# Order of the expert pipeline in an attention and mixture-of-experts kernel: output product before gate-up, four constant products instead of seven, first write into each sum as a plain scatter

## The diff under test

Three things. On TensorE the output product of expert s-3 goes ahead of the gate-up of expert s-1, behind the transposes of step s; on VectorE the scaling of that output likewise goes ahead of the hidden rows of expert s-1. ScalarE's order is unchanged. The constant products before the experts go from seven to four. The first addition into each of the four sums becomes a plain indirect write (the sums hold zeros then).

```diff
--- before.py
+++ after.py
@@ -530,12 +530,14 @@
             def add_expert(e):
                 a, j = sum_of(e), e % GRP
                 pool.wait_ge(v_ye, e + 1)
+                where = bass.IndirectOffsetOnAxis(ap=meta[:, j, 2:3].bitcast(U32), axis=0)
                 if adds_before(e, a):
                     pool.wait_ge(added[a], 16 * adds_before(e, a))
-                pool.indirect_dma_start(
-                    sums[a], bass.IndirectOffsetOnAxis(ap=meta[:, j, 2:3].bitcast(U32), axis=0),
-                    ye[:, j % NACC, :], None, bounds_check=ACCROWS - 1, oob_is_err=True,
-                    compute_op=ALU.add).then_inc(added[a], 16)
+                    pool.indirect_dma_start(sums[a], where, ye[:, j % NACC, :], None, bounds_check=ACCROWS - 1,
+                                            oob_is_err=True, compute_op=ALU.add).then_inc(added[a], 16)
+                else:
+                    pool.indirect_dma_start(sums[a], where, ye[:, j % NACC, :], None, bounds_check=ACCROWS - 1,
+                                            oob_is_err=True).then_inc(added[a], 16)
 
             for e in range(E):
                 add_expert(e)
@@ -961,7 +963,7 @@
 
             pe.wait_ge(v_slot, TPB * B)
             pe.wait_ge(g_scat, 16 * K * B * TPB)
-            keep_warm(7)
+            keep_warm(4)
             pe.wait_ge(g_rcol, HC)
             pe.wait_ge(s_ew, 16 * 3 * EARLY // GRP)
 
@@ -974,6 +976,13 @@
                     for k in range(HC):
                         last = nc.tensor.transpose(bank[j % 2][:, k * CAP:(k + 1) * CAP], xe[:, j, k * P:(k + 1) * P], ident)
                     last.then_inc(p_xeT, 1)
+                if not (first and j < 3):
+                    q = (j - 3) % GRP
+                    pe.wait_ge(a_hidT, s - 2)
+                    if not (first and j < 5):
+                        pe.wait_ge(v_ye, s - 4)
+                    mm(bank[6 + q % 2][:, 0:H], hidT[:, q % 2, :], expert_w[0:I, s - 3, HC * (GU + 1):EW],
+                       start=True, stop=True).then_inc(p_ye, 1)
                 if not (first and j < 1) and not (last_ and j > 0):
                     q = (j - 1) % GRP
                     pe.wait_ge(a_xeT, s)
@@ -990,13 +999,6 @@
                     if not (first and j < 4):
                         pe.wait_ge(a_hidT, s - 3)
                     nc.tensor.transpose(bank[4 + q % 2][0:I, 0:CAP], hid[:, q % 2, :], ident).then_inc(p_hidT, 1)
-                if not (first and j < 3):
-                    q = (j - 3) % GRP
-                    pe.wait_ge(a_hidT, s - 2)
-                    if not (first and j < 5):
-                        pe.wait_ge(v_ye, s - 4)
-                    mm(bank[6 + q % 2][:, 0:H], hidT[:, q % 2, :], expert_w[0:I, s - 3, HC * (GU + 1):EW],
-                       start=True, stop=True).then_inc(p_ye, 1)
 
             for j in range(GRP):
                 expert_steps(0, j, True, False)
@@ -1287,6 +1289,15 @@
 
                         dve.wait_ge(added[j % NACC], 16 * (2 * i - 1 + j // NACC))
                     V.tensor_copy(meta[:, j, 0:3], xe[:, j, H:H + 3]).then_inc(v_meta, 1)
+                if not (first and j < 3):
+                    q = (j - 3) % GRP
+                    dve.wait_ge(p_ye, s - 2)
+                    dve.wait_ge(a_w, s - 2)
+                    if not (first and j < 3 + NACC):
+
+                        dve.wait_ge(added[q % NACC], 16 * (2 * i + (-1 if j < 3 else (j - 3) // NACC)))
+                    V.tensor_scalar(ye[:, q % NACC, :], bank[6 + q % 2][:, 0:H], gatew[:, q:q + 1], meta[:, q, 1:2],
+                                    ALU.mult, ALU.mult).then_inc(v_ye, 1)
                 if not (first and j < 1) and not (last_ and j > 0):
                     q = (j - 1) % GRP
                     gu = bank[2 + q % 2]
@@ -1297,15 +1308,6 @@
                     link(V.scalar_tensor_tensor(hid0[:, q % 2, :], tanhg[:, q % 2, :], 1.0, gu[:, 0:I], ALU.add, ALU.mult))
                     V.scalar_tensor_tensor(hid[:, q % 2, :], hid0[:, q % 2, :], 0.5, gu[:, I:GU],
                                            ALU.mult, ALU.mult).then_inc(v_hid, 1)
-                if not (first and j < 3):
-                    q = (j - 3) % GRP
-                    dve.wait_ge(p_ye, s - 2)
-                    dve.wait_ge(a_w, s - 2)
-                    if not (first and j < 3 + NACC):
-
-                        dve.wait_ge(added[q % NACC], 16 * (2 * i + (-1 if j < 3 else (j - 3) // NACC)))
-                    V.tensor_scalar(ye[:, q % NACC, :], bank[6 + q % 2][:, 0:H], gatew[:, q:q + 1], meta[:, q, 1:2],
-                                    ALU.mult, ALU.mult).then_inc(v_ye, 1)
 
             clear()
             for j in range(GRP):
```

## What the kernel has to compute

```python
x = x + ga * attention(layernorm(x) * (1 + ca) + sa)
h = layernorm(x) * (1 + cb) + sb              # 1024 tokens x 256
topw, topi = top_k(softmax(h @ router_weight.T), 8)
xe = zeros(64, 128, 256).at[expert, pos].set(h repeated 8 times, mode='drop')
g, u = split(einsum('ech,ehf->ecf', xe, gate_up_proj), 2)
ye = einsum('eci,eih->ech', silu(g) * u, down_proj)
y = sum over the 8 picks of ye[expert, pos] * topw
x = x + gb * y
```

## Where the time went without the edit

| | before |
|---|---|
| median of 3 runs | 353.84 us (352.54 to 354.34) |
| the profiled execution's own time | 353.32 us |
| its span in the trace | 351.5 us |
| TensorE clock granted, mean | 0.896 |
| busy share: PE, DVE, ACT, POOL | 77%, 59%, 40%, 50% |
| experts, first constant product to last addition's issue | 199.46 to 328.65 us |

### Profiler output for the unedited kernel

The page is one execution under the profiler, slowest core; times in us unless marked ns, Lnnn a source line. Parts: engine busy times, 40 slices in busy tenths (PEclk is TensorE's granted clock), DMA queues, the critical chain, the costliest instruction groups (busy, mean ns, idle before and its releaser), DMA issues.

```text
span 351.5 us, 6793 instructions
## 1 busy us (share of the span) xinstructions
PE 269.5 (77%) x1825; PEld 181.4 (52%) x1825; DVE 207.6 (59%) x602; ACT 141.5 (40%) x408; POOL 176.0 (50%) x167
## 2 busy tenths in 40 slices
PE   8797999999999989797730397988899898993000
PEld 4344567566655665464310185777677676771000
DVE  2638888798679947921650044664665565554086
ACT  3117158416731772163220054655555455551000
POOL 3700000003555254646667416888888888888300
PEclk9599999999999999999655599999999999998555
DMA  4960299999999922212229599999999999856983
GB/s 139 349 220 3 44 314 333 340 386 324 277 280 270 254 86 73 80 47 91 91 90 269 175 264 270 240 213 230 229 214 229 195 154 133 131 71 76 247 275 120
DMA packets 67550, 68.78 MB, mean 196 GB/s; under 512 B 5489, under 2 KB 64166, under 8 KB 67528
## 3 DMA queue, kind: packets, MB, share of 16 engines
q1 hardware_dynamic: 55240, 52.09, 51.2%
q0 software_dynamic: 12288, 16.42, 25.0%
HBM read 37.77 MB, written 31.21 MB: 196 GB/s over the span
## 4 chain that ended last, share of the span: by engine, by line
PE 35%; DMA 23%; issue 15%; DVE 13%; ACT 7%; POOL 5%; SPq 1%; DVEq 0%; POOLq 0%; ACTq 0%
DMA sum<-stage 19%; PE bank L757 7%; POOL slot_rows L518 4%; PE bank L716 4%; PE bank L817 3%; PE bank L833 3%; PE bank L831 2%; ACT kz L601 2%; DVE arena L1323 2%; DMA arena<-sum 2%; DVE stage L1307 2%; PE bank L828 2%; ACT arena L582 2%; PE bank L863 2%; PE bank L790 2%
## 5 line engine op out<-in xcount | busy, mean ns | idle before, releaser
L535 POOL DMA_INDIRECT sum<-stage x64 | 98.8, 1543 | 30.1 <-DVE stage L1307 14.6
L518 POOL DMA_INDIRECT slot_rows<-stage x48 | 47.7, 994 | 34.8 <-issue 13.3
L1307 DVE TENSOR_SCALAR stage<-bank,stage 128x256 f32<-128x256 f32 x64 | 34.7, 543 | 42.5 <-DMA sum<-stage 35.8
L984 PE MATMUL bank<-arena,stage 128*128 (+1 forms) x256 | 53.0, 329 | 0.2 <-ACT stage L682 0.2
L716 PE MATMUL bank<-onesb 128*128 128x512 bf16 x105 | 34.0, 470 | 17.7 <-DMA slot_rows<-rows,slot_idx 16.6
L998 PE MATMUL bank<-arena,stage 96*128 (+1 forms) x128 | 41.9, 408 | 1.2 <-DVE stage L1307 1.2
L682 ACT ACTIVATE stage<-bank 128x256 f32<-128x256 f32 x64 | 24.5, 384 | 42.2 <-PE bank L975 31.9
L984 PEld LDWEIGHTS bank<-arena,stage 128*128 128x128 f32 x256 | 40.3, 190 | 1.2 <-ACT stage L682 0.4
L506 POOL COPY stage<-slot_idx 128x16 uint32<-128x16 uint32 x3 | 0.6, 198 | 73.0 <-DMA sum<-zero_row 65.0
L1110 DVE TENSOR_REDUCE rmax<-bank 128x2 f32<-128x512 f32 (+1 forms) x48 | 30.1, 682 | 3.6 <-PE bank L790 2.3
L992 PE MATMUL bank<-cst,stage 128*96 128x128 f32 x64 | 18.8, 294 | 13.0 <-DVE stage L1298 9.8
(11 more groups left out here) (142 smaller groups left out, 469.3 us busy)
## 6 DMA issues: line engine op xcount, KB each, us to landing
slot_rows<-zero_row SPq DMA_DIRECT2D x8, 1040.0 KB, 13.5
stage<-slot_rows SPq DMA_DIRECT2D x64, 130.0 KB
arena<-in_gate_up SPq DMA_DIRECT2D x10, 768.0 KB
sum<-zero_row SPq DMA_DIRECT2D x4, 1152.0 KB, 12.4
arena<-in_gate_up SPq DMA_DIRECT2D x24, 192.0 KB
arena<-sum SPq DMA_DIRECT2D x16, 256.0 KB, 6.1
arena<-in_down SPq DMA_DIRECT2D x5, 768.0 KB
arena<-in_down SPq DMA_DIRECT2D x12, 192.0 KB
```

The source lines that it names most:

```text
L518: pool.indirect_dma_start(slot_rows, bass.IndirectOffsetOnAxis(ap=idx[:, t, k:k + 1], axis=0), src[:, t, :], None, bounds_check=SLOTS - 1, ...
L535: pool.indirect_dma_start(sums[a], bass.IndirectOffsetOnAxis(ap=meta[:, j, 2:3].bitcast(U32), axis=0), ye[:, j % NACC, :], None, bounds_ch ...
L984: last = mm(bank[2 + q % 2][:, 0:GU + 1], xeT[:, q % 2, k * CAP:(k + 1) * CAP], expert_w[:, s - 1, k * (GU + 1):(k + 1) * (GU + 1)], start ...
L1307: V.tensor_scalar(ye[:, q % NACC, :], bank[6 + q % 2][:, 0:H], gatew[:, q:q + 1], meta[:, q, 1:2], ALU.mult, ALU.mult).then_inc(v_ye, 1)
```

## Expected

GpSimd's 1.85 us an expert bounded the stage; a 1.95 us ring replaces it, +4.8 us, less 1.4 for the start is +3.4, plus 2 for lost catching up, plain-scatter saving lost: 359.0 us, range 350.5 to 365.0.

## On the chip

Slower: a run takes 4.0% more time than it did.

The changed kernel takes 367.49 us (median of 10 runs, 364.13 to 369.88) where the kernel before took 353.80 us (median of 10, 351.43 to 356.93) beside it: ratio 1.0396, 95% interval 1.0356 to 1.0436. It is slower by some 14 us. The profiled execution has a span of 367.5 us against 351.5.

What follows compares the result with a forecast made beforehand.

Steps and rivals of the forecast that it cites:

- GpSimd bounded the stage before: Expert stage before the change: GpSimd sets the pace with its additions, 1.85 us an expert; TensorE comes round faster.
- the ring would replace it: Gate-up, ScalarE's hidden copy, output product, next gate-up: slower than GpSimd's 1.85 us, +4.8 us; opposite case 348.8 us, faster 0.25.
- From gate-up to hidden copy: TensorE to ScalarE: the copy of the hidden rows starts 1.15 us after the gate-up starts, behind tanh and exponential.
- The length of the ring: Gate-up to next gate-up on TensorE through ScalarE's copy: 1.90 us, or 1.95 with a weight load not hidden.
- From the copy's start to the output product: ScalarE to TensorE: the hidden copy takes 0.27 us, getting back to TensorE 0.05.
- From the output product to what follows it: TensorE: 0.43 us for the output product before the next gate-up.
- A start 1.4 us earlier: Start of the experts: fewer constant products, about 0.6 us, and an earlier first output, some 0.8, bring the first addition forward.
- The plain scatters: First four scatters on GpSimd: 0.99 us each against 1.54, 2.2 us for four, but lost as outputs come too slowly.
- Holes of some 2 us: TensorE no longer catches up after late row loads or turns of the loop, hidden by buffers before: another 2 us.
- VectorE's new order: Start: the first output no longer waits behind TensorE's gate-up and VectorE's gate arithmetic, some 0.8 us gained together.

## Looking back

### Why the prediction was right in direction and too small in size

**The main cause.** The kernel is slower since the new order on TensorE closes a ring of dependencies through ScalarE that is longer than GpSimd's pace. GpSimd could issue an addition every 1.85 us; in the new order the way from TensorE over ScalarE and back takes 2.08 us: gate-up, tanh, exponential, hidden copy, output product, next gate-up. Expert outputs then arrive later than GpSimd asks for them. TensorE's order alone, on the kernel before, took 370.75 us with the same mean pace of 2.11 us as the whole change (367.49 us). The exponential moved behind the hidden copy took 0.15 us out of the ring and 9 us out of the time (358.43 us), and the same move on the kernel before took nothing away (ratio 1.004). Both orders put back gave 353.61 us, ratio 1.001.

**The sum, as the traces have it.** The end hangs on the addition of expert 60: from its start to the end of the span it is 29.9 us before (321.57 to 351.5) and 29.7 after (337.80 to 367.5). From the fifth addition to it are 56 steps: 103.7 us before, 118.3 after, +14.6. First to fifth addition -0.9. First constant product to first addition +0.2 (9.51 and 9.75). Tail -0.2. Together +13.7 us, the difference of the medians. The rest of the 16.0 us between the two spans, 2.3 us, arose ahead of the experts, in the part that the change doesn't touch (first constant product at 199.46 and at 201.75); over all seven traces that point lies anywhere between 197.7 and 202.3.

**That GpSimd bounded the stage before, and that the ring would replace it: right.** The prediction named the ring step by step. From gate-up to hidden copy it said 1.15 us, and 1.14 was measured.

**The length of the ring: the step that failed.** It said 1.90 us, or 1.95 with a weight load that is not hidden; 2.08 was measured. Two terms of that sum were taken from places where they were smaller:

- From the copy's start to the output product 0.32 us was said (0.27 and 0.05 to get across); it is 0.41 in nearly all of the stage. TensorE's code gives the experts' first and last steps outside a loop and the rest in loops of eight steps. In the changed kernel the eight products outside (the first five and the last three) start 0.32 or 0.33 us after the copy does, as was said. Of the 56 in the loops the first of each turn starts 0.52 or 0.53 us after it, the other 49 start 0.40 to 0.43. The kernels with TensorE's order alone and with the exponential moved show the same split. So the 0.05 is a figure of the code outside the loops and was used for the code in them, where it is 0.14. In the loops the waits are for values worked out from the loop's counter; whether that is the cost, no run here separates. A copy and its product outside the loops of the changed kernel:

```profile
213.09 0.27 ACT L701 ACTIVATE stage<-bank 96x128 f32<-96x128 f32 x1
...
213.42 0.70 PE L984 MATMUL bank<-arena,stage 96*128 96x256 f32 x2 [0.32 <-ACT stage L701]
```

- From the output product to what follows it 0.43 us was said, read where the product's weights had been loaded ahead of it. In the kernel before:

```profile
207.95 0.30 PEld L998 LDWEIGHTS bank<-arena,stage 96*128 96x128 f32 x2
```

  That load starts 0.11 us before its product (208.06). In the new order the weights of this product are the very copy that it waits for, so load (278.78) and product (278.79) start together, and the next gate-up comes 0.53 us behind. It is not what follows that makes the difference: where load and product start together in the kernel before, the transposes behind them also come after 0.53 us.

```profile
277.60 0.30 PEld L998 LDWEIGHTS bank<-arena,stage 96*128 96x128 f32 x2
277.61 0.69 PE L998 MATMUL bank<-arena,stage 96*128 x2
...
278.14 0.38 PE L975 MATMUL bank<-cst,stage 128*128 128x128 f32 x2
```

Together 0.13 us above the 1.95, in 63 steps 8.2 us: nearly all of the 8.5 us that the predicted 359.0 us lacks. That it comes out so closely is partly chance: the start came 1.6 us later than was said, and from the last addition to the end it took 23.1 us instead of 24.4. A small error in a ring is multiplied by the number of turns, and the whole gain or loss was the small difference of two paces, 0.10 us by the prediction and 0.23 by the trace.

**A start 1.4 us earlier: missed.** The first addition came 9.75 us after the first constant product instead of 9.51. The clock was at 1.2 GHz for 8.1 us after it instead of 3.6, and the first gate-up took 1.65 us instead of 0.92. In four traces with seven constant products the clock reached 2.4 GHz after 3.4, 3.6, 4.4 and 5.3 us, in three with four after 5.5, 6.5 and 8.1. Every trace with four was later than every one with seven, but with seven traces and a spread of some 2 us in either group the number of products isn't shown as the cause; and the first addition came after 9.3 to 10.7 us with seven and after 8.8 to 9.8 with four. With four products, the plain writes and the old orders the time was the same as before within half a per cent. The Trainium skill (TensorE: Matmul & The Clock Gate, "What's actually happening") says that the number of matmuls that run cold differs between runs of one kernel. No kernel here was traced twice, but the two with ScalarE's exponential moved or not and seven products, 5.3 and 3.6 us, have the same TensorE program ahead of that point and fit it.

**The plain scatters: as said, as far as the runs show.** Each took 1.00 us or less instead of 1.54. The prediction said that the gain would be lost, as outputs don't come at that rate, and in the changed kernel GpSimd stood about 1 us for an output ahead of the second to the fifth. First to fifth took 0.9 us less than before in the changed kernel and 1.3 less with both orders put back, but the kernel before has a hole of 1.5 us in that stretch that comes and goes: with seven constant products, additions only, the old orders and the exponential moved, the stretch took 7.46 us instead of 8.93. So no gain of the plain writes is shown.

**Holes of some 2 us: right in size.** The mean step from the fifth addition on is 2.11 us, the ring 2.085 (277.24 to 281.41 are two turns), so 56 steps leave about 1.5 us. They stand at the turns of the loop, which the prediction had named: once in eight steps two output products come 2.20 and 2.18 us behind the one before (at 270.35 and 272.53, after 268.15) instead of 2.08 or 2.09, seven times some 0.2 us.

**What the prediction didn't see.** VectorE's new order was counted as a gain of the start alone. Put alone on the kernel before it costs 10 us (364.32 us, pace 2.04): output product, scaling, hidden rows, their transpose and the next product make a ring of 1.98 us. In the whole change TensorE's product no longer stands behind that transpose, the hidden rows are ready 0.9 us early, and this ring doesn't act: TensorE's order alone has the pace of the whole change. The two losses, 16 and 10 us, do not add.

### What to carry to other kernels

Before an instruction is moved forward in a pipeline over several engines, follow its input back until the walk comes to the same instruction of the next turn; if every link lies in one step, that is a ring, and where its length in the steady state is above the pace of the busiest engine, the ring sets the pace. Take the links from places where the same waits hold and in the code that runs most often: a weight load that ran ahead in the old order is exposed in the new one, and a crossing of 0.05 us outside the loop was 0.14 us in it. Two moves that belong together can each be harmful alone, so undoing one half of a change measures a kernel of its own and not that half's share.

### What the hardware showed beyond what was expected

- TensorE's product started 0.05 us after the end of the copy that it waited for in steps outside the loops and 0.14 us after it in the loops, in three kernels.
- On ScalarE small operations of 0.25 us start 0.15 us apart (278.09, 278.24, 278.38): moving one out of the ring saved 0.15, not 0.25.
- GpSimd's record of the first addition before the change is 1.58 us long, but it landed 7.49 us after its start, and the last plain write to the slots, 0.97 us long in its record (197.21), landed 2.00 us after its start by the chain of waits. The Trainium skill (Perfetto Trace Analysis, "DMA Instruction — SWDGE (GPSIMD)") says that the profiled end of such an instruction is the end of descriptor generation and not of the data's movement; the trace agrees. The pace of 1.85 us is one of issuing: 1.54 us of record and 0.30 between two, at nearly every step of the kernel before.
